# Slot rows of two kinds kept side by side and fetched together, with the second token product inside a slot's product

**Trace summary.** The page is one execution under the profiler, slowest core; times in us unless marked ns, Lnnn a source line. Parts: engine busy times, 40 slices in busy tenths (PEclk is TensorE's granted clock), DMA queues, the critical chain, the costliest instruction groups (busy, mean ns, idle before and its releaser), DMA issues.

```text
span 598.9 us, 8816 instructions
## 1 busy us (share of the span) xinstructions
PE 555.8 (93%) x3067; PEld 433.1 (72%) x3067; DVE 339.7 (57%) x701; ACT 202.7 (34%) x381; POOL 249.6 (42%) x320
## 2 busy tenths in 40 slices
PE   2579999999999999999999999999999999998993
PEld 1568778878897868787787778777888888853441
DVE  6993657755666546665575573575863543653110
ACT  1792134533333424242334330247330240321110
POOL 3305675657665656565755430112001001065562
PEclk9989999999999999999999989999999999998998
DMA  8395566666765665666689730007500053679451
GB/s 225 92 321 164 161 183 176 170 181 175 204 175 167 177 178 154 170 176 167 186 238 309 281 114 18 2 2 236 145 1 1 0 191 129 230 228 379 166 159 55
DMA packets 36029, 97.07 MB, mean 162 GB/s; under 512 B 5215, under 2 KB 5455, under 8 KB 35827
## 3 DMA queue, kind: packets, MB, share of 16 engines
q0 software_dynamic: 17520, 56.58, 32.3%
q1 hardware_dynamic: 18463, 39.91, 21.1%
HBM read 83.66 MB, written 14.68 MB: 164 GB/s over the span
## 4 chain that ended last, share of the span: by engine, by line
PE 49%; DMA 3%; issue 3%; DVE 2%; POOL 2%; ACT 1%; POOLq 0%; DVEq 0%; ACTq 0%
PE bank L1433 24%; PE bank L1425 14%; PE bank L1474 5%; PE bank L1441 3%; PE bank L1551 2%; DMA ring<-x_rows,idx 2%; DMA ys<-y_rows,token 1%; POOL out L721 1%; POOL ring L666 1%; PE bank L1617 0%; PE bank L1654 0%; POOL ys L715 0%; DVE attl L1236 0%; POOL res L715 0%; DVE x L1256 0%
## 5 line engine op out<-in xcount | busy, mean ns | idle before, releaser
L666 POOL DMA_INDIRECT ring<-x_rows,idx x180 | 180.0, 1000 | 69.6 <-issue 45.1
L869 ACT ACTIVATE ering<-bank,nmax 125x256 f32<-125x256 f32 x160 | 62.7, 475 | 96.7 <-PE bank L1425 39.6
L1474 PE MATMUL bank<-ring,oh 125*125 125x512 f16 x360 | 83.9, 383 | 1.4 <-DMA ring<-x_rows,idx 1.2
L1474 PEld LDWEIGHTS bank<-ring,oh 125*125 125x125 f16 x360 | 48.8, 138 | 30.3 <-issue 3.8
L1200 DVE TENSOR_REDUCE nmax<-bank 125x2 f32<-125x512 f32 x80 | 51.5, 686 | 28.8 <-PE bank L1425 28.5
L706 POOL TENSOR_SCALAR tmp<-mv 125x4 f32<-125x4 f32 (+1 forms) x6 | 1.5, 255 | 121.8 <-DVE mv L1394 88.6
L1425 PE MATMUL bank<-fw,yT 128*128 x104 | 48.6, 616 | 2.5 <-issue 1.4
L1551 PE MATMUL bank<-v,ering 125*128 125x65 f32 x320 | 42.3, 276 | 0.7 <-ACT ering L869 0.7
L1551 PEld LDWEIGHTS bank<-v,ering 125*128 125x128 f32 x320 | 39.3, 194 | 1.1 <-issue 1.0
L1425 PE MATMUL bank<-kv,eqT 128*125 128x65 f32 x320 | 38.8, 268 | 0.0
L1425 PEld LDWEIGHTS bank<-kv,eqT 128*125 128x125 f32 x320 | 37.8, 189 | 0.6 <-issue 0.5
(11 more groups left out here) (238 smaller groups left out, 1166.2 us busy)
## 6 DMA issues: line engine op xcount, KB each, us to landing
fw<-in_L_ffn_W SPq DMA_DIRECT2D x2, 2048.0 KB, 14.0
fw<-in_L_ffn_W SPq DMA_DIRECT2D x4, 1024.0 KB, 8.5
ring<-x_rows,idx POOLq DMA_INDIRECT x180, 3.7
gst<-in_x SPq DMA_DIRECT2D x10, 224.0 KB
acc_kept<-gst SPq DMA_DIRECT2D x10, 224.0 KB
acc<-acc_kept SPq DMA_DIRECT2D x1, 2240.0 KB
wqk<-in_L_mix_Wqkv SPq DMA_DIRECT2D x1, 2048.0 KB, 10.0
w1s<-in_L_mix_W SPq DMA_DIRECT2D x1, 2048.0 KB, 30.3
```

Of the source, the lines that this page charges most:

```text
L666: gp.indirect_dma_start(out=ring[:, b, :].bitcast(F32), out_offset=None, in_=d_x16, in_offset=bass.IndirectOffsetOnAxis(ap=idx[:, b:b + 1] ...
L869: e = nc.scalar.activation(ering[:, 2 * (t % 2) + w, i * NF:(i + 1) * NF], bank[0:T, i * NF:(i + 1) * NF], ACT.Exp, bias=nmax[:, g % 4, i: ...
L1474: nc.tensor.matmul(P[AGG][0:T, :], oh[:, b, :], ring[0:T, b, k * D:(k + 1) * D], start=opens and k == 0, stop=False, skip_group_check=True)
```

**Starting point.**

| What | Before |
| --- | --- |
| median time, us | 596.68 |
| profiled execution: its own time / its span, us | 600.66 / 598.9 |
| TensorE busy, share of the span | 93% |
| VectorE, ScalarE, GpSimd busy | 57%, 34%, 42% |
| share of the chain that ended last on TensorE | 49% |
| DMA share and GB/s, 524 to 530 us | 0.84, 286 |
| DMA share and GB/s, 546 to 550 us | 1.03, 384 |
| DMA share and GB/s, 568 to 575 us | 0.55, 172 |
| gathers of the normalised rows, issue to landing, us (min / median / max) | 3.3 / 3.6 / 7.4 |
| gathers of the residual rows, the same | 3.3 / 4.0 / 8.8 |

**Reference program.**

```python
x = x + gnn(xn) + mix(xn)            # 1250 x 512
y = layernorm(x)
mem = sum(y[..., 0] > BINS)          # which of 8 experts, per row
for k in range(8):
    out += (mem == k) * (y @ W[k])
x = x + out
```

**Modification.** The two DRAM arrays become the left and right halves of one, `slot_rows`, and a slot's rows of both kinds come by one gather of 4 KB a row into one tile `yr`. In GpSimd's order the gathers of slots 4 to 7 are issued together once both kinds of rows of the last group are written, then the scatters of slots 0 to 3, and then, for each slot, the gather for four slots further on and the scatter. The second token product stands between the second and the third of the four matmuls of slot 2's product, and in every slot's product the expert's number is read before the wait for `yT`. The SBUF places of the slots' tiles are laid out anew.

```diff
@@ -297,16 +297,11 @@
     assert o_q <= o_fw_end and o_fw_end + 2 * C * ST * 4 <= o_late
     yT = at("yT", [128, 2, C * ST], F32, o_fw_end)
     o_route = o_x + ROWS
-    o_second = o_v + FULL * D * 4
-    ys_at = [o_v + s * D * 4 for s in range(FULL)] + [o_second + s * D * 4 for s in range(SLOT_TILES)]
-    res_at = ([o_r + s * D * 4 for s in range(FULL)] + [o_a + s * D * 4 for s in range(NT)] +
-              [o_x + s * D * 4 for s in range(SLOT_TILES - NT)])
-    in_hn = SLOT_TILES - (o_r - o_second) // (D * 4)
-    for s in range(in_hn):
-        ys_at[SLOTS - 1 - s] = o_x + (SLOT_TILES - NT + s) * D * 4
-    ys = [at(f"ys{s}", [ST, D], F32, ys_at[s]) for s in range(SLOTS)]
-    res = [at(f"res{s}", [ST, D], F32, res_at[s]) for s in range(SLOTS)]
-    assert FULL * D * 4 <= C * M * 4 and o_r + FULL * D * 4 <= o_x and SLOT_TILES - NT + in_hn <= NT
+    LONG = 2 * D * 4
+    homes = [(o_v, o_v + FULL * LONG), (o_v + FULL * LONG, o_r), (o_r, o_x + ROWS), (o_a, o_a + ROWS)]
+    rows_at = [a + s * LONG for a, b in homes for s in range((b - a) // LONG)][:SLOTS]
+    yr = [at(f"yr{s}", [ST, 2, D], F32, rows_at[s]) for s in range(SLOTS)]
+    assert len(rows_at) == SLOTS and FULL * LONG <= C * M * 4
 
     def small(name, shape, dtype):
         size = 2 if dtype in (F16, BF16) else 4
@@ -396,8 +391,8 @@
 
     d_x16 = nc.dram_tensor("x16_rows", (N, D), F32, kind="Internal").ap()
     d_acc = nc.dram_tensor("acc_kept", (T, NT * D), F32, kind="Internal").ap()
-    d_y = nc.dram_tensor("y_rows", (N + 1, D), F32, kind="Internal").ap()
-    d_res = nc.dram_tensor("residual_rows", (N + 1, D), F32, kind="Internal").ap()
+    d_rows = nc.dram_tensor("slot_rows", (N + 1, 2 * D), F32, kind="Internal").ap()
+    d_y, d_res = d_rows[:, 0:D], d_rows[:, D:2 * D]
 
     with ExitStack() as ctx:
         P = [ctx.enter_context(nc.psum_tensor(f"bank{i}", [128, 512], F32)) for i in range(8)]
@@ -414,8 +409,7 @@
         ld_x = [sem(f"ld_x{g}") for g in range(3)]
         rows_out = {k: sem(k + "_rows_out") for k in ("y", "res", "zero")}
         rows_early = {k: sem(k + "_rows_early") for k in ("y", "res")}
-        ld_ys = [sem(f"ld_ys{i}") for i in range(SLOTS)]
-        ld_res = [sem(f"ld_res{i}") for i in range(SLOTS)]
+        ld_rows = [sem(f"ld_rows{i}") for i in range(SLOTS)]
         out_written = sem("out_written")
         consts = sem("consts")
         edge_tab = sem("edge_tab")
@@ -710,16 +704,16 @@
 
             for g in range(3):
                 rstd_by_stats(3, g)
-            def fetch(rows, to, s, signal, used=None):
+            def fetch(s, used=None):
                 with if_used(gp, s, used):
-                    gp.indirect_dma_start(out=to[s][:, :], out_offset=None, in_=rows,
+                    gp.indirect_dma_start(out=yr[s][:, :, :].rearrange("p w d -> p (w d)"), out_offset=None, in_=d_rows,
                                           in_offset=bass.IndirectOffsetOnAxis(ap=token[:, s:s + 1], axis=0)
-                                          ).then_inc(signal[s], 16)
+                                          ).then_inc(ld_rows[s], 16)
 
             def hand_out(s):
                 evacuated(gp, ("ffn", s))
                 gp.indirect_dma_start(out=out, out_offset=bass.IndirectOffsetOnAxis(ap=token[:, s:s + 1], axis=0),
-                                      in_=res[s][:, :], in_offset=None, bounds_check=N - 1, oob_is_err=False
+                                      in_=yr[s][:, 1, :], in_offset=None, bounds_check=N - 1, oob_is_err=False
                                       ).then_inc(out_written, 16)
 
             for g in range(2):
@@ -729,28 +723,22 @@
             gp.wait_ge(rows_early["res"], 32 * 2)
             evacuated(gp, ("tokens", 0))
             for s in range(FULL):
-                fetch(d_y, ys, s, ld_ys)
+                fetch(s)
             rstd_by_stats(4, 2)
-            for s in range(FULL):
-                fetch(d_res, res, s, ld_res)
             evacuated(gp, ("tokens", 1))
             gp.wait_ge(rows_out["y"], 32)
-            ahead = FULL + 3
+            gp.wait_ge(rows_out["res"], 32)
+            ahead = FULL + 4
             for s in range(FULL, ahead):
-                fetch(d_y, ys, s, ld_ys)
+                fetch(s)
             used = slot_tiles(gp)
-            gp.wait_ge(rows_out["res"], 32)
-            for s in range(FULL, ahead - 1):
-                fetch(d_res, res, s, ld_res)
-            for s in range(SLOT_TILES):
-                if s + ahead < SLOTS:
-                    fetch(d_y, ys, s + ahead, ld_ys, used)
-                if s + ahead - 1 < SLOTS:
-                    fetch(d_res, res, s + ahead - 1, ld_res, used)
-                for k in range(2 * s, min(2 * s + 2, FULL)):
-                    hand_out(k)
-                with if_used(gp, FULL + s, used):
-                    hand_out(FULL + s)
+            for s in range(FULL):
+                hand_out(s)
+            for s in range(FULL, SLOTS):
+                if s + 4 < SLOTS:
+                    fetch(s + 4, used)
+                with if_used(gp, s, used):
+                    hand_out(s)
             written = gp.alloc_register("pool_written")
             gp.reg_mul(written, used, 16)
             gp.reg_add(written, written, 16 * FULL)
@@ -1400,8 +1388,8 @@
 
             def add_rows(s):
                 bank = filled(ve, ("ffn", s))
-                ve.wait_ge(ld_res[s], 16)
-                read_out(nc.vector.tensor_tensor(res[s][:, :], bank[:, :], res[s][:, :], ALU.add), ("ffn", s))
+                ve.wait_ge(ld_rows[s], 16)
+                read_out(nc.vector.tensor_tensor(yr[s][:, 1, :], bank[:, :], yr[s][:, 1, :], ALU.add), ("ffn", s))
 
             for s in range(FULL):
                 add_rows(s)
@@ -1679,19 +1667,23 @@
             expert = pe.alloc_register("pe_expert")
 
             def transpose_slot(s):
-                pe.wait_ge(ld_ys[s], 16)
-                transposes(("yT", s), [ys[s][:, c * 128:(c + 1) * 128] for c in range(C)], ST, 128,
+                pe.wait_ge(ld_rows[s], 16)
+                transposes(("yT", s), [yr[s][:, 0, c * 128:(c + 1) * 128] for c in range(C)], ST, 128,
                            ffn_filled["yT"])
 
-            def multiply_slot(s):
-                evacuated(pe, ("yT", s))
+            def multiply_slot(s, between=None):
                 pe.reg_load(expert, exr[0:1, s:s + 1])
                 e = pe.snap(expert, min_val=0, max_val=NB - 1)
                 with pe.If(e > EARLY - 1):
                     pe.wait_ge(ld["fw_late"], 32)
+                evacuated(pe, ("yT", s))
                 bank = begin(("ffn", s))
-                product(bank[:, :], [(yT[:, s % 2, c * ST:(c + 1) * ST], fw[:, bass.ds((e * C + c) * D, D)])
-                                     for c in range(C)]).then_inc(ffn_filled["ffn"], 1)
+                for c in range(C):
+                    ins = nc.tensor.matmul(bank[:, :], yT[:, s % 2, c * ST:(c + 1) * ST],
+                                           fw[:, bass.ds((e * C + c) * D, D)], start=(c == 0), stop=(c == C - 1))
+                    if c == 1 and between:
+                        between()
+                ins.then_inc(ffn_filled["ffn"], 1)
 
             pe.wait_ge(blocks_ready, 1)
             transpose_slot(0)
@@ -1701,8 +1693,7 @@
             transpose_slot(2)
             multiply_slot(1)
             transpose_slot(3)
-            tokens(1, NT, SLOT_TILES)
-            multiply_slot(2)
+            multiply_slot(2, lambda: tokens(1, NT, SLOT_TILES))
             multiply_slot(3)
             used = slot_tiles(pe)
             transpose_slot(FULL)
```

More of the change, by code:

```diff
@@ L90, in build @@
     EARLY = 5
-    assert FIRST == GROUPS[1][0] + GROUPS[1][1] and FIRST * T < FAR and SURE_TILES > 3
+    assert FIRST == GROUPS[1][0] + GROUPS[1][1] and FIRST * T < FAR and SURE_TILES > 4
     def tiles(g):
```

**Forecast.** TensorE was taken as busy nearly everywhere, the change acting on the last 75 us. 1.0 us at slot 4's product plus 2.8 us of late gathers, less 0.2, gave 3.6 us: 593.1 us, range 590.6 to 596.4.

**After the run.** The kernel now needs 1.5% more time.

The changed kernel took 607.06 us (median of four, 602.07 to 608.01) against 596.53 us for the kernel before: 1.0152 times as long, 95% interval 1.0107 to 1.0198. Measured again beside other kernels it took 603.52 us against 596.86 us, ratio 1.012 (1.0064 to 1.0176). The forecast was 593.1 us.

A forecast was written before the change was run, and what follows sets the result against it.

The forecast's parts named there:

- The tail behind the last store: After the last product: the tail keeps its form; only a later first output store costs 0.2 us.
- The strongest way to a slower kernel: Doubled gathers land 3.4 us later, shifting slots 0 to 3, ranks and tokens; about 598.2 us; slower by over 0.2%: 0.11.
- 1.2 had been estimated: Slot 1's gather, now 512 KB, and the ranks, routing and tokens following it come 1.2 us later.
- Late gathers in the second half: Slot 11 starts at 582.71 instead of 579.95; two issues a slot and four slots of lead take back 2.8 us.
- The gap before slot 2's product and the slow products of slots 2 and 3: With the token product inside slot 2's product, the gap and slow stretch go, about 3 us.
- The slower landing of slots 4 and 5: Their gathers, asked for some 2 us later, land slower while the last experts' 3 MB load is under way.
- 3 less 1 less 1.2: About 3 us won at slots 2 and 3, about 1 lost by the later token product, 1.2 by 512 KB gathers.
- Slot 4's product, put 1.0 us earlier by the forecast: Slot 4's product starts at 551.6 instead of 552.63; only about 1 of the 3 us remains there.

**Why the prediction was wrong.**

The forecast was 3.6 us faster. The kernel became 10.5 us slower by the medians of the first measurement (607.06 against 596.53) and 6.7 us slower by those of the second (603.52 against 596.86). The main cause is GpSimd's closing drain, 8.572 us instead of 4.162, which nothing overlaps. Two steps of the prediction failed: the tail that was to stay, and the slots' stage, where the lower clock was to go and did not.

- **The tail behind the last store was said to keep its form. This step failed, and it is the main cause of the slower kernel.** GpSimd's closing drain, an instruction at the end of its program, grew from 4.162 to 8.572 us, and nothing else runs then, so the program ends 4 us later (tail 7.6 and 11.6 us). It follows the number of indirect transfers that GpSimd issued in the whole program, which the combined gather took from 219 to 206. With 13 spare gathers added over 70 us ahead of the first slot's gather, where GpSimd was idle, the drain was 4.162 us again and the kernel took 598.07 us, where the changed kernel took 603.52 us beside it. The forecast counted what fewer transfers save and never asked what else goes by their number. The profile's page could not warn of it: it does not count a drain as busy. Its hint is the gap between the last issue and the span's end.
- **The strongest way to a slower kernel was said to be gathers that land 3.4 us later.** Slot 1's landed 1.65 us later in the first trace (5.09 instead of 3.44 us; 1.2 had been estimated) and 1.97 us later in the second (5.41). Taking the first four slots' gathers apart brought 3.44 us back, and the kernel still took 603.03 us. That was not the main cause of the loss.
- **Late gathers in the second half were to be won, 2.8 us, by fewer issues and a longer lead.** The size was right: slots 7 to 11 went from 18.36 to 15.49 us, 2.87 us. Fewer issues were not needed for it: with two gathers a slot again, but GpSimd's new order and its lead of four slots kept, the same slots took 15.49 us as well.
- **The gap before slot 2's product and the slow products of slots 2 and 3 were to go, 3 us, of which 1.0 would be left at slot 4's product. This is the second step that failed.** The gap and the slow products went: with the token product moved alone the stage (first slot's gather to last store) was 2.1 us shorter than before, at the full clock throughout. But with the gathers of 4 KB rows the lower clock was back at two other places. The kernel before had one half-clock stretch in this stage, at 542.1 us. The changed kernel had two: slot 0's product took 5.05 instead of 3.69 us, behind the longer wait for slot 1's rows, and slot 4's 6.33 instead of 3.71 us, behind a wait for its own and slot 5's rows. Those 4.0 us more than paid back the 2.87 us. The slower landing of slots 4 and 5 was named but put at nothing: the forecast's terms, 3 less 1 less 1.2, already leave only 0.8 us. Slot 4's product, put 1.0 us earlier by the forecast, started 28.86 us after the first gather's issue instead of 27.27 us.
- **So the stage was forecast 3.6 us shorter and came out 1.3 us longer in the first trace** (65.91 and 67.25 us), 1.7 us in the second. Against the forecast that is a miss of 4.9 to 5.3 us, larger than the tail's 4.0; with the drain restored by the spare gathers the kernel was still 0.3% slower than before (ratio 1.0034), not faster. An estimate of what the clock did: 3.4 us at half the clock in the stage before and 10.2 us after cost up to 1.7 and 5.1 us, so at the full clock the stages could be as short as 64.2 and 62.1 us.

Stage and tail make 5.3 to 5.7 us of loss shown in the traces. Part of the first measurement's larger loss lay ahead of the slots, where the changed kernel's first trace is 1.95 us late; a second trace of the same kernel is there 3.3 us earlier than the kernel before, so this need not be an effect of the change. The kernel before has one trace only, of an execution 4.1 us above its median, so how long its stage is in the median execution is not known. What stays open is 1 to 1.4 us by which the second measurement's loss exceeds stage and tail, and the like with the spare gathers (ratio 1.0034, though its one trace has no longer stage or tail than the kernel before). Open too is which wait the clock falls behind: with the token product moved alone TensorE waited 2.1 us for slot 4's rows, and slot 4's product still took 3.71 us.

Three pages of the Trainium skill bear on this. "DMA: Bandwidth & Descriptors" of the Trainium skill, section "Anatomy of one DMA — SWDGE (gpsimd) path", gives a transfer about 2.0 us plus its bytes at 436 GB/s. By that, as an estimate, 512 KB instead of 256 KB would cost 0.6 us more; here it cost 1.65 to 1.98 us, with the DMA engines 0.81 to 0.88 busy, so on a loaded queue the measurement decides. "TensorE: Matmul & The Clock Gate" of the Trainium skill, section "HAM oscillation — how this bites in real kernels", tells of matmuls that run slowly behind each wait for a transfer. The products of slots 0 and 4 agree (5.05 and 6.33 us instead of 3.7); slot 4's 3.71 us behind a 2.1 us wait, with the token product moved alone, does not. "VectorE: DVE Perf Modes" of the Trainium skill, section "The DRAIN you can't avoid", calls the drains that the runtime puts at a program's start and end about 12 ns on all engines. The closing drains of the changed kernel, which the trace puts down to the kernel's own source, took 8 ns on ScalarE, 17 ns on VectorE, 1.5 us on TensorE and 8.572 us on GpSimd; whether they are of the kind that the page means no run shows, and the measurement decides.

**What to carry to other kernels.**

Before counting a saving of issues on GpSimd, look at what lies between its last store and the span's end: in this kernel that stretch is a drain of 4 to 9 us which depends on how many indirect transfers went before, so fewer transfers can end later. Merging two gathers also merges their deadlines: the rows that are needed late then delay the rows that are needed first. Try an order of issues apart from a merge: here the new order and lead won the 2.87 us without it, and the kernel with two gathers a slot was the fastest of all (595.32 us, 0.9953 times the kernel before). And a trace's slow matmuls stay won only if no other wait grows: moved alone, the token product left a stage at the full clock; together with the larger gathers it left two low stretches instead of one.

**What the runs showed of the hardware that was not expected.**

The closing drain of GpSimd is repeatable to the nanosecond and goes by the count of transfers: 4.162 us in four kernels with 219, whatever the row size, the packets (17520 or 18352) and the bytes; 8.572 us in two kernels (three traces) with 206; 8.899 us with 210. All of these transfers have 128 rows, so a count of rows would fit as well. From 206 to 210 it grew by 0.327 us, 0.082 us a transfer; carried on to 219 that would be 9.6 us, and it was 4.162. One guess is a cost that grows with each transfer and starts afresh at some count between 210 and 219; three counts do not settle it, no run looked for that point, and the mechanism was not tried. Nor was it tried whether a store or a plain transfer from GpSimd counts as a gather does.
